# Step 0's sigmoids and the experts' shares as tanh of the half, and one table load moved to the end of the attention

## The chip, the cores and the metric

The kernel runs on the 8 cores of one Trainium2 chip. Every core computes all keys and values, and then the outputs of its own 90 of the 709 tokens of each of 4 sequences. The metric is the device time of the slowest core in microseconds (us).

## The reference

The inputs are 4 images of 196 x 196 and 4 texts of 512 tokens. Patches become tokens, an attention block with layer norms and a GELU MLP follows, and then a mixture of 8 LSTM experts, of which each token uses its top 2.

```python
h = tok_ref(x, W, b, token, pos); h = concatenate([h, txt], axis=1)          # 4 x 709 x 128
h = h + attn_ref(layernorm(h), ...)        # 8 heads, relative bias, exact GELU in the MLP
h = h + ffn_ref(layernorm(h), ...)

# ffn_ref: flat_x has one row for each token; the LSTM runs over the 4 sequences as its 4 steps
logits = flat_x @ router_w + router_b
top_vals, top_idx = top_k(logits, 2)
rw = softmax(top_vals)                     # = sigmoid(gap), sigmoid(-gap) of the two top values
mask = top_idx == arange(E)                # an expert sees a zero row for a token that is not its own
# one expert:
gates = xt @ Wi + h @ Wh + b
i_, f_, g_, o_ = split(gates, 4)
c = sigmoid(f_) * c + sigmoid(i_) * tanh(g_)
h = sigmoid(o_) * tanh(c);  y_t = h @ Wo + bo
y = sum over the 2 chosen experts of rw * mask * y
```

## The kernel before, in words

The program is written engine by engine: each of TensorE (PE), VectorE (DVE), ScalarE (ACT), GpSimd (POOL) and SyncE has its own function, and its instructions run in the order in which that function issues them. Engines meet through semaphores alone (`wait_ge`, `then_inc`). There are two phases, `front_phase` (tokens, norm, attention of all 4 sequences; the closing MLP of sequences 0 and 1 is mixed in) and `expert_phase`, from about 102 us of the profiled core on. The closing of sequences 2 and 3 ("group 1": projection, norm, MLP, norm, routing) runs inside the expert phase, between the experts' work.

The experts' work is 32 units, `UNITS`: step 0 to 3, in each the 8 experts. Unit u is step u // 8, expert u % 8. Units 0 to 7 (step 0) have 91 columns and the gates i, g, o only (the cell starts at zero); units 8 to 15 have 181 columns, units 16 to 23 have 180, units 24 to 31 have 90, all with i, g, f, o. For each unit:

- PE (`unit`, L1430 for the input's part, L1429 for the state's) fills a PSUM bank with the gates. It may run two units ahead of ACT's reads. From unit 8 on it needs the starting state of its expert, `start1_ready` for units 8 to 15.
- ACT (`gate_values`, L1231) applies sigmoid or tanh with the expert's bias, in the order i, g, then `tanh_c` of the unit before (L1238), then the rest.
- POOL (`inputs`) multiplies i and g: L1286 in step 0, where this is the cell itself, L1290 later. POOL also fills starting states (`fill1` L1305, `fill2` L1310), weighs hidden states (`weigh` L1299) and computes the norms' reciprocal roots (`norm_rstd` L119, L122).
- DVE (`forget` L1340, `cell` L1346, `hidden` L1351) does the rest of the cell, and `choose1` (L1335) writes the masked starting state for step 1; `choose2` and `choose3` do so for steps 2 and 3.

Each loop is indexed by u, and a line such as `if u == 7: third_residual(...)` places a piece of group 1's closing in the queue of its engine at that unit. On DVE these are `third_residual` (u = 7), `third_norm` (u = 8), `choose_experts` (u = 10) and `lay_out_routes` (u = 11), all placed before `forget`, `cell` and `choose1` of the same u. On PE they are `turn_tokens`, `route` and `turn_routes` (u = 9, 10, 12). PE's `spread0` and `spread1` (L1453) copy the routes to all partitions for ACT to read.

ACT holds one table of functions at a time. A load (ACT_TABLE_LOAD) stands wherever the next function is not in the loaded one: exp in the attention, gelu in the MLP, sigmoid and tanh in the gates. `keep_busy` (L209) issues matmuls on a constant tile whose result nobody reads.

Of the kernel before, what the change touches and what calls it, by code (L numbers as in the profile page):

```python
# [144 lines left out]
def closing_tensors():  # L145
# [5 lines left out]
        "w2": ([NQ, 2, BG], F32), "chose": ([NQ, 2, B, E], F32), "both": ([NQ, 2, 5, E], F32),  # L151
# [7 lines left out]
    part_ready rest_ready rt_ready rt_turned routes_ready  # L159
# [85 lines left out]
def choice_weights(act, c, S, gr):  # L245

    act.wait_ge(S["gap_ready"], gr + 1)
    act.activation(c["w2"][:, 0, :], c["gap"][:], ACT.Sigmoid)
    act.activation(c["w2"][:, 1, :], c["gap"][:], ACT.Sigmoid, scale=-1.0).then_inc(S["w2_ready"], 1)
# [96 lines left out]
def lay_out_routes(dve, keep, c, S, gr):  # L346
# [38 lines left out]
def front_phase(nc, d, keep, c, C, ps, loads):  # L385
# [5 lines left out]
    with ExitStack() as ctx:  # L391
# [8 lines left out]
            "oT": ([P, 2, NQ], F32), "inv": ([P, NQ], F32), "head_sum": ([P, P], F32), "spare": ([P, 4], F32),  # L400
# [169 lines left out]
        def _(act):  # L570
# [94 lines left out]
            for n in range(N + TURN_LAG + 2):  # L665
# [17 lines left out]
                if n == 21:  # L683
                    gelu(act, keep, c, C, closing_bank, 0, 0)

        @block.gpsimd
        def _(pool):
# [72 lines left out]
            pool.wait_ge(loads["outputs"], 16 * 3)  # L760
            for part in range(3):
# [153 lines left out]
        def _(pe):  # L915
# [188 lines left out]
            keep_busy(pe, keep, ps[:, 2 * BANK:3 * BANK], 6)  # L1104


def expert_phase(nc, d, keep, c, C, ps, loads):
# [11 lines left out]
    with ExitStack() as ctx:  # L1119
# [8 lines left out]
            spread0_psum spread0_read spread1_psum spread1_read gate_psum gate_read ig_ready fc_ready c0_ready c_ready  # L1128
# [93 lines left out]
        def _(act):  # L1222
            def gate_values(u, places):
                if u >= 3:
                    act.wait_ge(S["h_ready"], u - 2)
                for n, g in enumerate(order(u)):
                    if n // 2 != places:
                        continue
                    if n % 2 == 0:
                        act.wait_ge(S["gate_psum"], 2 * u + n // 2 + 1)  # L1230
                    act.activation(gate(u, g), gate_psum(u, g), ACT.Tanh if g == GG else ACT.Sigmoid,  # L1231
                                   bias=keep["b"][:, UNITS[u][1], g:g + 1]).then_inc(S["gate_read"], 1)
# [23 lines left out]
            choice_weights(act, c, C, 0)  # L1256
            for u in range(U):
# [18 lines left out]
                for e in due(u, 2, 3):  # L1276
# [4 lines left out]
        def _(pool):  # L1281
            def inputs(u):
                st, e = UNITS[u]
                pool.wait_ge(S["gate_read"], gates_before(u) + 2)
                if st == 0:
                    pool.tensor_tensor(result(u)[1], gate(u, IG), gate(u, GG), ALU.mult).then_inc(S["c0_ready"], 1)  # L1286
                else:
# [24 lines left out]
            for u in range(U + 1):  # L1312
# [8 lines left out]
                if u == 7:  # L1321
                    norm_rstd(pool, c, C, 5, NQ)
# [5 lines left out]
                for e in due(u, 2, 4):  # L1328
                    fill2(e)

        @block.vector
        def _(dve):
# [55 lines left out]
            for u in range(U + 1):  # L1388
# [28 lines left out]
        def _(pe):  # L1417
# [192 lines left out]
```

## Time and profile before

| what | value |
|---|---|
| three runs | 195.53 us median (194.09 to 196.51) |
| the profiled execution | 195.06 us |
| span of the slowest core, core 7 | 193.0 us |
| spans of the 8 cores | 187.8 to 193.0 us |
| PE busy | 170.0 us, 88% |
| DVE, ACT, POOL busy | 124.8 us, 115.6 us, 76.3 us |

The span of a core reaches from its first to its last instruction; the time of the execution has some 2 us around it (195.06 against 193.0). The page of the profile gives the busy time of each engine and the chain of work that ended last, read back from the last instruction. Of that chain 24% is "issue", 11% POOL and 6% PE, and it doesn't name a bound by itself. The timelines of single engines show where an engine sat idle before an instruction, and who released it. Granted clock is the share of full speed at which TensorE ran.

### The profile page before, as it was taken

To read this page: it belongs to the slowest core of one execution; us is meant where nothing else is said; L and a number is where in the kernel's file an instruction comes from. 1 tells how busy PE (TensorE), PEld (TensorE's weight loads), DVE (VectorE), ACT (ScalarE), POOL (GpSimd) and SP (SyncE) were. 2 spreads that over 40 slices of the span, in tenths; PEclk is the share of its full clock that TensorE was granted. 3 is DMA by queue.
4 is the path that set the end of the run, shared out by engine and by line. 5 is a ranking of instruction groups with operands and counts; after the bars stand their busy time and mean duration, and the time that the engine had idled before them with its cause. 6 is when DMAs were issued, how large, how long until landed. Compare 5 with 4: busy or idle time off the path is not lost. (4 is left out here: it accounts for less than half of the span.)

```text
span 193.0 us, 4465 instructions; the slowest of 8 cores (187.8 to 193.0 us)
## 1 busy us (share of the span) xinstructions
PE 170.0 (88%) x1521; PEld 147.1 (76%) x1521; DVE 124.8 (65%) x444; ACT 115.6 (60%) x314; POOL 76.3 (40%) x164
## 2 busy tenths in 40 slices
PE   7968779797799899999887599879799999999993
PEld 2767656676688798778766598769698888999991
DVE  5005966847774978895587604877858799955343
ACT  0200358497767578478725787656468778756561
POOL 0020867943510380241132504745436355334231
PEclk9999979999999999999999759999979999999999
DMA  6999924899950598910000000000000000000000
GB/s 165 235 314 285 275 71 110 185 228 209 196 103 7 151 211 321 295 54 0 3 0 0 5 0 2 0 0 3 0 0 3 2 13 0 3 0 10 3 0 21
DMA packets 7272, 16.81 MB, mean 87 GB/s; under 512 B 1746, under 2 KB 3426, under 8 KB 6994
## 3 DMA queue, kind: packets, MB, share of 16 engines
q1 hardware_dynamic: 6290, 14.11, 29.0%
q10 hardware_dynamic: 960, 2.43, 4.4%
q8 instruction: 12, 0.20, 0.5%
q14 instruction: 10, 0.08, 0.2%
HBM read 13.44 MB, written 0.18 MB: 71 GB/s over the span
## 5 line engine op out<-in xcount | busy, mean ns | idle before, releaser
L1231 ACT ACTIVATE e_gate<-ps,k_b 128x181 f32<-128x181 f32 (+3 forms) x120 | 39.0, 377 | 18.2 <-PE ps L1430 17.0
L1430 PE MATMUL ps<-k_n2T,k_Wi 128*128 128x90 f32 (+1 forms) x240 | 43.3, 277 | 0.0
L1430 PEld LDWEIGHTS ps<-k_n2T,k_Wi 128*128 128x128 f32 x240 | 39.7, 201 | 0.2
L1429 PE MATMUL ps<-e_start,k_Wh 128*128 128x181 f32 (+1 forms) x128 | 34.0, 348 | 2.6 <-DVE e_start L1335 2.6
L1290 POOL TENSOR_TENSOR e_ig<-e_gate 128x181 f32<-128x181 f32 (+2 forms) x24 | 11.3, 470 | 34.4 <-ACT e_gate L1231 34.4
L1429 PEld LDWEIGHTS ps<-e_start,k_Wh 128*128 128x128 f32 x128 | 19.8, 195 | 5.1 <-DVE e_start L1335 3.3
L673 ACT ACTIVATE f_logits<-f_logits,f_top 120x709 f32<-120x709 f32 x18 | 16.0, 887 | 10.7 <-DVE f_top L854 10.7
L1025 PE MATMUL ps<-f_kS,f_q_hi 128*120 128x512 f32 (+1 forms) x48 | 17.6, 366 | 1.0 <-DMA f_kS<-f_k_lo 1.0
L854 DVE CUSTOM_DVE_ANT_0 f_logits<-ps,f_bias 120x709 f32<-120x709 f32 x18 | 16.0, 894 | 3.6 <-issue 3.6
L1035 PE MATMUL ps<-k_ident,f_logits 120*128 120x120 f32 x108 | 14.8, 268 | 3.4 <-ACT f_shared L657 1.7
L921 PE MATMUL ps<-f_w_tok,f_shared 128*128 128x128 f32 (+5 forms) x120 | 14.8, 280 | 2.7 <-DMA f_shared<-in_patches 2.5
L921 PEld LDWEIGHTS ps<-f_w_tok,f_shared 128*128 128x128 f32 (+5 forms) x120 | 13.7, 166 | 4.4 <-DMA f_shared<-in_patches 3.2
L1035 PEld LDWEIGHTS ps<-k_ident,f_logits 120*128 120x128 f32 x108 | 11.6, 140 | 5.8 <-issue 2.4
L881 DVE COPY f_shared<-ps 128x360 f32<-128x360 f32 x24 | 12.7, 530 | 4.2 <-PE ps L1035 3.8
L582 ACT ACTIVATE k_Wi<-k_Wh,f_shift,f_rstd 128x128 f32<-128x128 f32 x16 | 6.6, 484 | 14.8 <-POOL f_shift L734 14.8
L1025 PE MATMUL ps<-f_kS,f_q_lo 128*120 128x512 f32 (+1 forms) x48 | 14.2, 331 | 0.0
L501 POOL TENSOR_TENSOR f_oT<-f_oT,f_inv 128x90 f32<-128x90 f32 x7 | 2.5, 364 | 27.2 <-DVE f_inv L887 27.1
L1447 PE MATMUL ps<-k_Wo,e_hs 128*90 128x128 f32 x64 | 12.3, 285 | 1.1 <-POOL e_hs L1299 1.0
L1429 PE MATMUL ps<-e_state,k_Wh 128*128 128x90 f32 x64 | 12.1, 271 | 0.0
L657 ACT ACTIVATE f_shared<-ps 128x360 f32<-128x360 f32 x24 | 11.2, 465 | 1.1 <-PE ps L1035 1.0
L801 DVE BATCH_NORM_STATS2 f_stats<-k_Wh 128x6 f32<-128x128 f32 x16 | 3.5, 281 | 12.8 <-DMA k_Wh<-in_text 12.8
L1351 DVE TENSOR_TENSOR e_state<-e_gate,e_tc 128x181 f32<-128x181 f32 (+1 forms) x16 | 7.5, 468 | 5.9 <-ACT e_tc L1238 5.4
(158 smaller groups left out, 370.6 us busy)
## 6 DMA issues: line engine op xcount, KB each, us to landing
k_Wi<-in_Wi SPq DMA_DIRECT2D x1, 2048.0 KB, 10.8
k_Wh<-in_Wh SPq DMA_DIRECT2D x1, 2048.0 KB, 16.8
f_bias<-in_bias SPq DMA_DIRECT2D x6, 332.3 KB, 9.0
f_shared<-in_patches ACTq DMA_DIRECT2D x3, 574.0 KB, 10.7
k_Wh<-in_text SPq DMA_DIRECT2D x4, 384.0 KB, 14.6
f_kS<-f_k_hi SPq DMA_DIRECT2D x8, 177.5 KB, 3.8
f_kS<-f_k_lo SPq DMA_DIRECT2D x8, 177.5 KB, 4.6
k_w_mlp<-in_w_mlp SPq DMA_DIRECT2D x2, 256.0 KB, 7.3
```

The costliest lines, as they stand in the source:

```text
L657: act.activation(probs_at(n, 0), turned_at(0), ACT.Copy).then_inc(S["turned_act"], 1)
L673: act.activation(logits_at(n)[:, 0:T], logits_at(n)[:, 0:T], ACT.Exp, bias=s["top"][:, n:n + 1], scale=-1.0).then_inc(S["exp_done"], 1)
L854: dve.tensor_tensor_reduce(logits_at(n)[:, 0:T], scores_at(n)[:, 0:T], s["bias"][:, n % RT, :], -1.0, HIGHEST, ALU.add, ALU.min, s["top"][ ...
L881: dve.tensor_copy(probs_at(n, 1), turned_at(1)).then_inc(S["turned_dve"], 1)
L921: return pe.matmul(tokens_psum(b, t)[0:m, :], patches[0:rows, b, k, first:first + m], w_tok[0:rows, k, :], start=k == 0, stop=k == PCH - 1)
L1025: ins = pe.matmul(scores_at(n)[:, x:y], q, s["kS"][:, g, b % RING, x:y], start=part == "q_hi", stop=part == "q_lo")
L1035: ins = pe.transpose(turned_at(half)[:, t, :], logits_at(n)[:, k0:k0 + P], keep["ident"][0:ROWS, 0:ROWS])
L1231: act.activation(gate(u, g), gate_psum(u, g), ACT.Tanh if g == GG else ACT.Sigmoid, bias=keep["b"][:, UNITS[u][1], g:g + 1]).then_inc(S["g ...
L1290: pool.tensor_tensor(s["ig"][:, rank(u) % 2, 0:WIDTH[st]], gate(u, IG), gate(u, GG), ALU.mult).then_inc(S["ig_ready"], 1)
L1429: pe.matmul(out, keep["Wh"][:, e, cols], begin(u, H), start=True, stop=False)
L1430: ins = pe.matmul(out[:, 0:x.shape[1]], keep["Wi"][:, e, cols], x, start=st == 0, stop=True)
L1447: ins = pe.matmul(y, s["hs"][:, e, st, :], keep["Wo"][:, e, :], start=False, stop=e == E - 1)
```

## The change

The rewriting uses sigmoid(x) = (1 + tanh(x / 2)) / 2.

- **Step 0's gates.** i and o of units 0 to 7 are computed as tanh with scale 0.5 and half the bias (`b_half`, written once by POOL during the attention). POOL then turns them back: (t + 1) * 0.5 on i before its product, and on o behind it, with a wait of its own in between. `hidden` on DVE waits for o.
- **The shares.** One tanh on ACT in place of two sigmoids, and two small DVE instructions behind it.
- **The table.** The last act of the attention on ACT is a gelu of one element, which loads the table that holds gelu and tanh.
- **Order.** On PE, `mlp_inner` of group 1 now stands before `turn_routes(0)`, on ACT `gelu` before `keep_routes`. `third_residual`, `third_norm`, `choose_experts` and `lay_out_routes` on DVE move behind `choose1` of their u, the last two also one unit later. PE's `turn_tokens`, `route`, `turn_routes` of group 1 and all `spread1` come one unit later, as do ACT's reads of them and `choose2`. `norm_rstd(5)` on POOL moves behind the fills and weighing of u = 7.
- **`keep_busy`.** 7 in place of 6 matmuls at the attention's end, 1 more ahead of `route(0)`, 3 more in unit 1.

The diff, without the lines that declare tensors and semaphores:

```diff
@@ -245,8 +245,7 @@
     act.wait_ge(S["gap_ready"], gr + 1)
-    act.activation(c["w2"][:, 0, :], c["gap"][:], ACT.Sigmoid)
-    act.activation(c["w2"][:, 1, :], c["gap"][:], ACT.Sigmoid, scale=-1.0).then_inc(S["w2_ready"], 1)
+    act.activation(c["half"][:], c["gap"][:], ACT.Tanh, scale=0.5).then_inc(S["w2_ready"], 1)
@@ -353,6 +352,9 @@
     dve.wait_ge(S["w2_ready"], gr + 1)
+    dve.tensor_scalar(c["w2"][:, 0, :], c["half"][:], 0.5, 0.5, ALU.mult, ALU.add)
+    dve.tensor_scalar(c["w2"][:, 1, :], c["half"][:], -0.5, 0.5, ALU.mult, ALU.add).then_inc(S["shares_ready"], 1)
+    dve.wait_ge(S["shares_ready"], gr + 1)
     for k in range(2):
@@ -682,6 +684,8 @@
                     gelu(act, keep, c, C, closing_bank, 0, 0)
+            act.wait_ge(S["eps_ready"], 1)
+            act.activation(s["unused"][:], s["zero"][0:1, 0:1], ACT.Gelu)
@@ -758,6 +762,7 @@
             pool.wait_ge(loads["outputs"], 16 * 3)
+            pool.tensor_scalar(keep["b_half"][:], keep["b"][:], 0.5, None, ALU.mult).then_inc(C["b_half_ready"], 1)
             for part in range(3):
@@ -1101,7 +1106,7 @@
                     mlp_outer(pe, keep, c, C, closing_bank, 0)
-            keep_busy(pe, keep, ps[:, 2 * BANK:3 * BANK], 6)
+            keep_busy(pe, keep, ps[:, 2 * BANK:3 * BANK], 7)
@@ -1228,8 +1233,13 @@
                         act.wait_ge(S["gate_psum"], 2 * u + n // 2 + 1)
-                    act.activation(gate(u, g), gate_psum(u, g), ACT.Tanh if g == GG else ACT.Sigmoid,
-                                   bias=keep["b"][:, UNITS[u][1], g:g + 1]).then_inc(S["gate_read"], 1)
+                    e = UNITS[u][1]
+                    if UNITS[u][0] == 0 and g != GG:
+                        act.activation(gate(u, g), gate_psum(u, g), ACT.Tanh, bias=keep["b_half"][:, e, g:g + 1], scale=0.5
+                                       ).then_inc(S["gate_read"], 1)
+                    else:
+                        act.activation(gate(u, g), gate_psum(u, g), ACT.Tanh if g == GG else ACT.Sigmoid, bias=keep["b"][:, e, g:g + 1]
+                                       ).then_inc(S["gate_read"], 1)
@@ -1254,26 +1264,27 @@
...
             choice_weights(act, c, C, 0)
+            act.wait_ge(C["b_half_ready"], 1)
             for u in range(U):
...
                     tanh_c(u - 1)
-                if u == 10:
+                if u == 11:
                     keep_turned(act, keep, C, bank7, 1)
...
                 if u == 2:
-                    keep_routes(act, keep, C, bank6, 0)
                     gelu(act, keep, c, C, bank7, 1, 0)
                     gelu(act, keep, c, C, bank4, 1, 1)
-                if u == 10:
+                    keep_routes(act, keep, C, bank6, 0)
+                if u == 12:
                     choice_weights(act, c, C, 1)
-                if u == 12:
+                if u == 13:
                     keep_routes(act, keep, C, bank7, 1)
...
                     read_spread0(u - SPREAD0)
-                for e in due(u, 2, 3):
+                for e in due(u, 2, 2):
                     read_spread1(e)
@@ -1283,7 +1294,11 @@
                 if st == 0:
+                    pool.tensor_scalar(gate(u, IG), gate(u, IG), 1.0, 0.5, ALU.add, ALU.mult).then_inc(S["i_ready"], 1)
+                    pool.wait_ge(S["i_ready"], u + 1)
                     pool.tensor_tensor(result(u)[1], gate(u, IG), gate(u, GG), ALU.mult).then_inc(S["c0_ready"], 1)
+                    pool.wait_ge(S["gate_read"], gates_before(u) + 3)
+                    pool.tensor_scalar(gate(u, OG), gate(u, OG), 1.0, 0.5, ALU.add, ALU.mult).then_inc(S["o_ready"], 1)
                 else:
@@ -1318,8 +1333,6 @@
                     norm_rstd(pool, c, C, 4, NQ)
-                if u == 7:
-                    norm_rstd(pool, c, C, 5, NQ)
                 for e in due(u, 1, 3):
@@ -1327,6 +1340,8 @@
                     fill2(e)
+                if u == 7:
+                    norm_rstd(pool, c, C, 5, NQ)
@@ -1348,6 +1363,8 @@
...
                 dve.wait_ge(S["tc_ready"], u + 1)
+                if UNITS[u][0] == 0:
+                    dve.wait_ge(S["o_ready"], u + 1)
                 dve.tensor_tensor(result(u)[0], gate(u, OG), s["tc"][:, u % 2, 0:WIDTH[UNITS[u][0]]], ALU.mult).then_inc(S["h_ready"], 1)
@@ -1390,23 +1407,23 @@
                     second_residual(dve, c, C, bank7, 1)
-                if u == 7:
-                    third_residual(dve, keep, c, C, 1)
-                if u == 8:
-                    third_norm(dve, keep, c, C, 1)
-                if u == 10:
-                    choose_experts(dve, keep, c, C, bank7, 1)
-                if u == 11:
-                    lay_out_routes(dve, keep, c, C, 1)
                 if u in LATER:
...
                     choose1(e)
-                for e in due(u, 2, 3):
+                for e in due(u, 2, 2):
                     choose2(e)
...
                     choose3(e)
+                if u == 7:
+                    third_residual(dve, keep, c, C, 1)
+                if u == 8:
+                    third_norm(dve, keep, c, C, 1)
+                if u == 11:
+                    choose_experts(dve, keep, c, C, bank7, 1)
+                if u == 12:
+                    lay_out_routes(dve, keep, c, C, 1)
                 for st in range(2):
@@ -1476,6 +1493,7 @@
...
             turn_tokens(pe, keep, C, bank5, 0, c["n2"], 2, C["n2_turned"])
+            keep_busy(pe, keep, bank4, 1)
             route(pe, keep, C, bank6, 0)
```

Three places of the instruction order matter below. On ACT, at the start of the expert phase up to the first units of step 0 (k_n2T is the turned input, c_gel the MLP's inner values, e_gate the gates), it was before:

```order
L242 ACTIVATE k_n2T<-ps 128x2x90
L248 ACT_TABLE_LOAD
L248 ACTIVATE c_w2<-c_gap 90x2
L249 ACTIVATE c_w2<-c_gap 90x2
L1231 ACTIVATE e_gate<-ps,k_b 128x91 x3
...
L255 ACTIVATE k_rtT<-ps 32x180
L236 ACT_TABLE_LOAD
L236 ACTIVATE c_gel<-ps,k_cols 128x180 x4
L1231 ACT_TABLE_LOAD
```

and it is now, from the attention's last rows to the same gelu, and at the first unit of step 1:

```order
L688 ACT_TABLE_LOAD
L688 ACTIVATE f_unused<-f_zero 1x1
...
L242 ACTIVATE k_n2T<-ps 128x2x90
L248 ACTIVATE c_half<-c_gap 90x2
...
L236 ACTIVATE c_gel<-ps,k_cols 128x180 x4
L254 ACTIVATE k_rtT<-ps 32x180
...
L1241 ACT_TABLE_LOAD
L1241 ACTIVATE e_gate<-ps,k_b 128x181 x2
```

Three loads have gone from this stretch; one stands ahead of it and one at unit 8. On POOL, at unit 6 of step 0, one L1286 stood between a fill and the norm. Now, from the fill of u = 5 to unit 7:

```order
L1320 COPY e_start1<-e_start1 128x2x90
L1297 TENSOR_SCALAR e_gate<-e_gate 128x91
L1299 TENSOR_TENSOR e_start1<-e_gate 128x91
L1301 TENSOR_SCALAR e_gate<-e_gate 128x91
L119 TENSOR_TENSOR c_veps<-c_mom,c_eps 90x2
L122 TENSOR_TENSOR c_rstd<-c_veps,c_minus_half 90x2
L1320 COPY e_start1<-e_start1 128x2x90
L1314 TENSOR_TENSOR e_hs<-e_start1,e_w 128x90
L1297 TENSOR_SCALAR e_gate<-e_gate 128x91
```

Each unit of step 0 has three POOL instructions where it had one. On DVE, `lay_out_routes` of group 1 (it begins with c_if8) came right behind `hidden` of unit 10. Now it comes behind this, all of u = 12:

```order
L1368 TENSOR_TENSOR e_state1<-e_gate,e_tc 128x181
L1355 TENSOR_TENSOR e_fc<-e_start1,e_gate 128x181
L1361 TENSOR_TENSOR e_state1<-e_fc,e_ig 128x181
L101 MEMSET e_spare 1x1
L1350 COPY_PREDICATED e_start1<-e_mask,e_start1 128x2x90
L347 CAST c_if8<-c_i8 90x16
```

Three instructions of unit 12's cell and its `choose1` now stand ahead of the layout on which PE's `turn_routes` waits.

## Rows read from the trace of the kernel before

**Rows 1.** Spans and mean granted clock, a core whose clock never fell.

```profile
core 1: 187.8 us, clock 1.000
```

**Rows 2.** Windows of core 7: stretch, length, busy time (instructions) by engine, granted clock, DMA.

```profile
108.00:112.00 4.00, 2.82 (x11) 2.69 (x11) 1.34 (x5) 3.53 (x10) 2.19 (x4) 0.54 0.01 2
...
138.00:143.00 5.00, 4.76 (x23) 4.29 (x24) 2.34 (x9) 3.19 (x12) 1.70 (x4) 0.66 0.00 0
```

**Rows 3.** ACT's timeline on core 7: start, duration, instruction, idle time before it.

```profile
104.00 1.28 ACT L248 ACT_TABLE_LOAD   x1
...
107.02 0.50 ACT L228 ACTIVATE c_x1T<-ps,k_cols 128x180 f32<-128x180 f32 x1 [0.75 <-PE ps L183]
...
109.87 1.28 ACT L236 ACT_TABLE_LOAD   x1
111.17 0.71 ACT L236 ACTIVATE c_gel<-ps,k_cols 128x180 f32<-128x180 f32 x2
...
113.08 1.28 ACT L1231 ACT_TABLE_LOAD   x1
```

**Rows 4.** PE's timeline on core 7.

```profile
109.18 0.33 PE L222 MATMUL ps<-k_ident_b,c_rt 90*32 90x90 bf16 x2 [1.52 <-DVE c_rt L377]
109.44 2.77 PE L192 MATMUL ps<-c_x1T,k_w_mlp 128*128 128x180 f32 x8
...
119.96 0.57 PE L1429 MATMUL ps<-e_start,k_Wh 128*128 128x181 f32 x2 [0.26 <-DVE e_start L1335]
...
127.70 0.57 PE L1429 MATMUL ps<-e_start,k_Wh 128*128 128x181 f32 x2 [0.98 <-DVE e_start L1335]
...
130.94 0.57 PE L1429 MATMUL ps<-e_start,k_Wh 128*128 128x181 f32 x2
...
137.01 0.38 PE L222 MATMUL ps<-k_ident_b,c_rt 90*32 90x90 bf16 x5 [0.78 <-DVE c_rt L377]
...
138.24 0.57 PE L1429 MATMUL ps<-e_start,k_Wh 128*128 128x181 f32 x2 [0.63 <-DVE e_start L1335]
...
142.73 0.57 PE L1429 MATMUL ps<-e_start,k_Wh 128*128 128x181 f32 x2
```

**Rows 5.** PE's timeline on core 1, at full clock.

```profile
107.64 1.49 PE L192 MATMUL ps<-c_x1T,k_w_mlp 128*128 128x180 f32 x8
...
116.41 0.57 PE L1429 MATMUL ps<-e_start,k_Wh 128*128 128x181 f32 x2 [0.56 <-DVE e_start L1335]
...
134.70 0.57 PE L1429 MATMUL ps<-e_start,k_Wh 128*128 128x181 f32 x2 [0.63 <-DVE e_start L1335]
...
137.20 0.44 PE L1453 MATMUL ps<-k_rtT,k_pick 32*128 32x180 bf16 x3
137.57 0.57 PE L1429 MATMUL ps<-e_start,k_Wh 128*128 128x181 f32 x2
```

**Rows 6.** L503 on POOL and DVE (min/median/max ns), POOL groups (busy, mean), one timeline row.

```profile
L503 POOL TENSOR_SCALAR k_att<-f_oT,k_b_v x7: 514/518/620, 56.4 to 98.4; 128x90 f32<-128x90 f32 x7
L503 DVE TENSOR_SCALAR k_att<-f_oT,k_b_v x1: 267/267/267, 101.8 to 101.8; 128x90 f32<-128x90 f32 x1
...
L1286 POOL TENSOR_TENSOR e_start<-e_gate 128x91 f32<-128x91 f32 x8 | 2.8, 351 | 9.4 <-ACT e_gate L1231 9.4
...
L122 POOL TENSOR_TENSOR c_rstd<-c_veps,c_minus_half 90x2 f32<-90x2 f32 x6 | 4.2, 708 | 0.5
...
109.17 0.86 POOL L276 TENSOR_TENSOR c_x1b<-c_x1b,c_shift 90x256 f32<-90x256 f32 x1
```

**Rows 7.** DVE's timeline on core 7: third residual's first and last, then unit 11's cell.

```profile
120.75 0.75 DVE L304 SCALAR_TENSOR_TENSOR c_yn<-c_r,c_mom,k_rows 90x128 f32<-90x128 f32 x2
...
122.70 0.24 DVE L112 BATCH_NORM_AGGREGATE c_mom<-c_stats 90x2 f32<-90x6 f32 x2
...
136.88 0.33 DVE L1340 TENSOR_TENSOR e_fc<-e_start,e_gate 128x181 f32<-128x181 f32 x1
...
138.08 0.34 DVE L1351 TENSOR_TENSOR e_state<-e_gate,e_tc 128x181 f32<-128x181 f32 x1
```

More of the change, by code:

```diff
@@ L150, in closing_tensors @@
         "v8": ([NQ, BG, 8], F32), "i8": ([NQ, BG, 8], U32), "if8": ([NQ, BG, 8], F32), "gap": ([NQ, BG], F32),
-        "w2": ([NQ, 2, BG], F32), "chose": ([NQ, 2, B, E], F32), "both": ([NQ, 2, 5, E], F32),
+        "w2": ([NQ, 2, BG], F32), "half": ([NQ, BG], F32), "chose": ([NQ, 2, B, E], F32), "both": ([NQ, 2, 5, E], F32),
         "wk": ([NQ, 2, BG, E], F32), "w": (by_e, F32), "rt": ([NQ, max(RT_PLACES), RT_ROWS], BF16), **norm_tiles(BG),
@@ L158 @@
     y_scaled h1_ready n2_turned n2T_ready route_psum lg_ready tops_ready gap_ready places_ready w2_ready step
-    part_ready rest_ready rt_ready rt_turned routes_ready
+    part_ready rest_ready rt_ready rt_turned routes_ready b_half_ready shares_ready
 """
@@ L399, in front_phase @@
             "bias": ([ROWS, RT, T], F32), "logits": ([ROWS, 3, TPAD], F32), "top": ([ROWS, B * RT], F32),
-            "oT": ([P, 2, NQ], F32), "inv": ([P, NQ], F32), "head_sum": ([P, P], F32), "spare": ([P, 4], F32),
+            "oT": ([P, 2, NQ], F32), "inv": ([P, NQ], F32), "head_sum": ([P, P], F32), "spare": ([P, 4], F32), "unused": ([1, 1], F32),
             "zero": ([P, PLACES], F32), "less_mean": ([P, 2, PLACES], F32), "shift": ([P, 2, PLACES], F32), **norm_tiles(PLACES),
@@ L1127, in expert_phase @@
         S = semaphores(nc, ctx, """
-            spread0_psum spread0_read spread1_psum spread1_read gate_psum gate_read ig_ready fc_ready c0_ready c_ready
+            i_ready o_ready spread0_psum spread0_read spread1_psum spread1_read gate_psum gate_read ig_ready fc_ready c0_ready c_ready
             tc_ready h_ready filled1 start1_ready filled2 chosen start2_ready start3_ready hs0_ready hs1_ready hs2_ready hs3_ready y_psum out_ready stored
@@ L1487, in _ @@
                 if u == 1:
+                    keep_busy(pe, keep, bank4, 3)
                     turn_tokens(pe, keep, C, bank7, 1, c["x1n"], 3, C["x_turned"])
                 if u == 2:
-                    turn_routes(pe, keep, c, C, bank6, 0)
                     mlp_inner(pe, keep, c, C, bank7, 1, 0)
                     mlp_inner(pe, keep, c, C, bank4, 1, 1)
+                    turn_routes(pe, keep, c, C, bank6, 0)
                 if u == 4:
                     mlp_outer(pe, keep, c, C, bank7, 1)
-                if u == 9:
+                if u == 10:
                     turn_tokens(pe, keep, C, bank7, 1, c["n2"], 4, C["n2_turned"])
-                if u == 10:
+                if u == 11:
                     route(pe, keep, C, bank7, 1)
-                if u == 12:
+                if u == 13:
                     turn_routes(pe, keep, c, C, bank7, 1)
@@ L1502, in _ @@
                     spread0(u - SPREAD0)
-                for e in due(u, 2, 3):
+                for e in due(u, 2, 2):
                     spread1(e)
@@ L1515, in build @@
             "n2T": ([P, B, ZW + 1], F32), "rtT": ([RT_ROWS, 2, max(RT_PLACES), NQ], BF16),
-            "Wi": ([P, E, 4 * HID], F32), "Wh": ([P, E, 4 * HID], F32), "Wo": ([P, E, HID], F32), "b": ([P, E, 4], F32),
+            "Wi": ([P, E, 4 * HID], F32), "Wh": ([P, E, 4 * HID], F32), "Wo": ([P, E, HID], F32), "b": ([P, E, 4], F32), "b_half": ([P, E, 4], F32),
             "bo": ([3 * E, HID], F32), "bo_p": ([3 * E, 3, HID], BF16),
```

## The prediction, made before the changed kernel was run

> **What bounds the kernel now.** I read the head of the page first: the profiled execution took 195.06 us, of which the span of core 7 is 193.0. The median of the runs shown is 195.53, 0.5 above it. All sums below are made against 195.06. Then I read the list of cores. Core 1 ran at full clock and needed 187.8 [rows 1], so core 7 lost time to a lower clock. The windows show where: core 7 was granted 0.54 from 108 to 112 us and 0.66 from 138 to 143 [rows 2]. That is the 1.2 GHz level for most of the first stretch and much of the second. Both came after PE had waited: 1.52 ahead of the routes' turn at 109.18, and 0.78 and 0.63 at 137.01 and 138.24 [rows 4].
>
> PE's timelines price both. From the MLP's first matmul to unit 8 core 7 takes 119.96 - 109.44 = 10.52, and core 1 takes 116.41 - 107.64 = 8.77. The first fall costs 1.75. From unit 13 to unit 14 core 7 takes 142.73 - 138.24 = 4.49, core 1 137.57 - 134.70 = 2.87. The second costs 1.62 [rows 4, 5].
>
> From unit 14 on no idle time is printed ahead of PE's units: PE alone sets the end, and a time won before unit 14 is won at the end. So the whole question is when unit 14 starts. It is 142.73 now [rows 4].
>
> **The table loads.** Each is 1.28 [rows 3]. The one at 104.00 ends at 105.28, about when the gap that its sigmoid needs is ready, so it hides and its removal is worth nothing. The two at 109.87 and 113.08 hold up everything behind them in ACT's queue. The load at the attention's end falls where ACT is idle: of the 3.5 ahead of the turned input it takes 1.3, and costs nothing. If that cover were gone it would cost 1.28. The one at unit 8 stands between unit 7's reads and unit 8's first gate. Below, POOL is later than ACT there, so I cost it at nothing, and at 1.28 if POOL were fast.
>
> No drain shows beside a load: the gelu starts at 111.17, 0.02 after the load [rows 3]. The Trainium skill (ScalarE: Activation LUTs, What ACT_TABLE_LOAD costs) adds some 1.4 us of draining to every switch, 2.66 in all. By it the load left at unit 8 would be 2.66 on ACT and the forecast up to 1.4 later; the trace has no room for it.
>
> **Start of step 0.** The scaled tokens are written at 107.02 + 0.50 = 107.52 [rows 3], and PE is through with unit 2 at 109.18 - 1.52 = 107.66 [rows 4]. So the MLP's inner matmuls start at 107.7, not 109.44, and take 1.49 at full clock [rows 5]. The routes need two more small DVE instructions and a wait, an estimate of 0.3 (bounds 0.15 and 0.5), so they are ready at 109.5 and PE waits some 0.3 for them, not 1.52. The gelus begin behind unit 2's gates at about 109.3, not 111.17, and ACT reaches unit 3's gates at 110.9, not at 113.08 + 1.28 = 114.36 [rows 3]. The PE stretch of core 1 (8.77, in it a wait of 0.56 [rows 5]) put at 107.7, with 0.3 for the routes, has PE ready for unit 8 at 116.2. The added fillers (4 matmuls in the expert phase) fill waits that exist, and I cost them at nothing, at most 0.1.
>
> **POOL takes over.** In step 0 POOL now does 2s + 0.35 for each unit: two scalings s and the product [rows 6]. No row shows s. The nearest is TENSOR_SCALAR with a per-partition operand on POOL, 0.52 to 0.62; the same one on DVE takes 0.27 [rows 6]. I take 0.45, nearer to POOL's, with ends 0.27 and 0.62. The Trainium skill (GPSIMD Engine Reference, Engine selection) sends elementwise work to VectorE but says that with one input GpSimd is roughly at line rate. By it s is near DVE's 0.27.
>
> With s = 0.45 a unit is 1.25. The residual's two instructions hold POOL until 110.9 (they ended at 109.17 + 0.86 = 110.03 [rows 6], and now come behind the three instructions of units 0 and 1, not behind one each). Units 2 to 5 end at 110.9 + 4 x 1.25 = 115.9, the first fill (as long as a product, 0.35) at 116.3, `choose1` 0.37 later: unit 8 starts at 116.7. Behind it: unit 6 (1.25), the norm (0.71 [rows 6] and some 0.4 ahead of it), fill and weighing (0.7), unit 7 (1.25), fill and weighing (0.7): 121.3. The second norm then waits for the third residual, which starts on DVE behind `choose1(1)` at 119.4 and lasts 122.94 - 120.75 = 2.2 [rows 7]: 121.6, so the norm ends at 122.7. Only then comes unit 8's product (0.5), the cell and `choose1(2)` (0.8). **Unit 10 starts at 124.0, against 127.70** [rows 4]. PE waits there some 2 us, where it waited 0.98. With s = 0.27 the residual still holds the chain and it is 123.4; with 0.62, 12 scalings of 0.17 more, less the 0.3 of waiting, make 125.7.
>
> **From unit 10 to 14.** Unit 10 to 11 took 3.24 with `route` in it [rows 4]; with `turn_tokens` instead it is about 3.1, and unit 11 to 12 now has the 3.24. So units 11 and 12 start at 127.1 and 130.35. Now `turn_routes`: before, it ran 137.01 - 130.94 = 6.07 after unit 11's start, of which PE waited 0.78 [rows 4]. Shifted by one unit the count starts at unit 12, but the layout now stands behind `forget`, `cell` and `choose1` of unit 12. Those three of unit 11 took 138.08 - 136.88 = 1.2 [rows 7]. With 0.3 for the shares the turn comes 7.57 after unit 12: 137.9, a wait of 2.3 in place of 0.78. The 0.63 ahead of unit 13 goes, since its `choose1` now precedes the layout. Unit 14 starts at 138.25. One group of `spread1`, 0.44 [rows 5], moves from ahead of it to behind, so it counts as 138.7.
>
> **The sum:** 142.73 - 138.7 = 4.0 us gained if the clock holds: 191.0. The first fall probably goes with its cause (PE idles little up to unit 8). But waits of 2 us at unit 10 and 2.3 at the turn stand where smaller ones preceded a fall, and the slowest of 8 cores decides. I count one fall, 1.62: **192.6 us**.
>
> **Rivals.**
>
> - *The clock holds* on the slowest core: 191.0, and 190.4 with s at its low end. For it: core 1 passed 0.56, 0.78 and 0.63 without a fall. Against: the new waits are longer. 0.27.
> - *The clock falls twice*, at unit 10 and at the turn: 192.6 + 1.75 = 194.4. 0.13.
> - *The scalings are as cheap on POOL as on DVE*: s = 0.27 [rows 6], unit 10 at 123.4, and with one fall 192.0. For it: a scaling reads one tensor, the product two. Against: POOL's own row at 0.52. 0.10. This is where the rule of the Trainium skill's GPSIMD Engine Reference cited above would lead.
> - *POOL becomes step 0's bound and the kernel is slower.* Place: units 2 to 7. Each 0.1 on s costs 12 x 0.1 = 1.2. The forecast's gain of 2.5 is gone at s = 0.66, just above POOL's slowest row (0.62); from there the kernel is slower than before: at s = 0.85 the time is 192.6 + 4.8 = 197.4, at 1.0 it is 199.2. For it: POOL's `pow` takes 0.71 for 2 columns [rows 6], so an operation can be dear there. Against: POOL's multiplies and adds of some 90 columns in these rows take 0.35 to 0.62. 0.08, most of it near 196 to 197.
> - *The loads were never in the way*, because PE's clock and the routes set step 0: the gain is only what the order gives, about 1, less 1.5 at the turn: 195.5. 0.04.
> - The forecast itself: 0.38.
>
> **The numbers.** The likeliest case gives 192.6. The range takes in the cheap and clean end (190.3) and two falls with s a little dearer (195.4). What a measurement of this kernel can tell from no change is 2%, 3.9 us: under 191.6 is faster, over 199.4 slower. Faster: the clean case (0.27), a part of the cheap one and of the forecast (0.05), 0.32. Slower: the far end of the POOL case and anything unforeseen, 0.06. Within 2%: 0.62.
>
> **What would show it.** Right: two loads fewer inside the expert phase, one at unit 8; the MLP's inner matmuls 1.7 us sooner against the turned input; POOL busy without a break from about unit 3 to unit 9; the wait of some 2 us ahead of unit 10, released by DVE's `choose1` with POOL's norm and product before it; the wait of some 2.3 at `turn_routes` of group 1; no fall of the clock ahead of unit 8. Wrong: s outside 0.27 to 0.62, PE not the bound behind unit 14 because `choose2` now has one unit less of lead, or a slowest core whose clock fell in another place than these two.

## The result, and the profile after

The changed kernel takes 197.2 us (median of 20 runs), the kernel before 195.35 (20 runs). The ratio is 1.009, its 95% interval 1.006 to 1.012: slower by 0.9%, where 192.6 was forecast, and outside the range. The profiled execution took 197.36, the one before 195.06. Medians are of all runs of a kernel; ratios, here and below, use only the fast runs, those in which no half of the chip ran slow and which lie within 1.5% of that kernel's fastest (17 of 20 here, 3 of 6 in e3 and e6, 4 of 12 in e7), and set them against runs of the kernel before made beside them.

The list of cores shows a spread that the span of the slowest hides: core, span, mean granted clock.

```profile
core 1: 191.7 us, clock 0.982
...
core 3: 188.5 us, clock 0.997
...
core 5: 195.5 us, clock 0.952
```

To compare cores and kernels I take away what happens before the change. ACT's copy of the turned input (L242 in both kernels) starts between 101.4 and 105.4 us, in every kernel of this study, and from there on a core has its own expert phase. Its length is the span less the start of that copy. On core 3 of the changed kernel it is 188.5 - 103.54 = **84.96**, on core 5 195.5 - 104.42 = **91.08**. The kernel before has 187.8 - 101.95 = 85.85 on core 1 [rows 1] and 193.0 - 103.66 = 89.34 on core 7. So on a core whose clock holds, the change wins 0.9 us. On the slowest core it loses 1.7, and the rest of the difference between the two profiled executions is where that core's phase began (104.42 against 103.66).

PE on core 3, at full clock (start, duration, instruction, idle time before it), answers to [rows 4, 5]:

```profile
107.37 1.49 PE L192 MATMUL ps<-c_x1T,k_w_mlp 128*128 128x180 f32 x8
108.90 0.26 PE L222 MATMUL ps<-k_ident_b,c_rt 90*32 90x90 bf16 x2
...
115.55 0.57 PE L1446 MATMUL ps<-e_start,k_Wh 128*128 128x181 f32 x2 [0.18 <-DVE e_start L1350]
...
123.32 0.57 PE L1446 MATMUL ps<-e_start,k_Wh 128*128 128x181 f32 x2 [2.02 <-DVE e_start L1350]
...
126.21 0.57 PE L1446 MATMUL ps<-e_start,k_Wh 128*128 128x181 f32 x2
...
137.38 0.38 PE L222 MATMUL ps<-k_ident_b,c_rt 90*32 90x90 bf16 x5 [2.63 <-DVE c_rt L379]
137.69 0.57 PE L1446 MATMUL ps<-e_start,k_Wh 128*128 128x181 f32 x2
...
143.44 0.57 PE L1446 MATMUL ps<-e_start,k_Wh 128*128 128x180 f32 x2
```

These are, in this order, the MLP's inner matmuls and the turn of group 0's routes with no wait, unit 8, unit 10 behind a wait of 2.02, unit 11, the turn of group 1's routes behind a wait of 2.63, and units 14 and 16. The same places on core 5:

```profile
124.21 0.57 PE L1446 MATMUL ps<-e_start,k_Wh 128*128 128x181 f32 x2 [2.04 <-DVE e_start L1350]
...
128.42 0.81 PE L1446 MATMUL ps<-e_start,k_Wh 128*128 128x181 f32 x2
...
139.84 0.56 PE L222 MATMUL ps<-k_ident_b,c_rt 90*32 90x90 bf16 x5 [2.63 <-DVE c_rt L379]
140.32 0.97 PE L1446 MATMUL ps<-e_start,k_Wh 128*128 128x181 f32 x2
...
145.75 0.97 PE L1446 MATMUL ps<-e_start,k_Wh 128*128 128x181 f32 x2
...
150.40 0.57 PE L1446 MATMUL ps<-e_start,k_Wh 128*128 128x180 f32 x2
```

The waits have the same length and the same releaser on both cores. What differs stands behind them. From unit 10 to unit 11 core 5 takes 4.21, core 3 2.89. From unit 14 to unit 16 it is 10.08 against 5.75: the clock stays down for nearly two units, and the first pair of matmuls of a unit takes 0.97 in place of 0.57. Windows of 1 us give core 5 a granted clock of 0.50, the 1.2 GHz level, in each one from 140 to 149. Longer windows say the same (stretch, length, busy time of PE, weight load, DVE, ACT and POOL, granted clock, DMA), core 5 twice, then core 3:

```profile
124.21:138.00 13.79, 12.96 (x84) 11.71 (x84) 9.12 (x40) 9.01 (x32) 6.86 (x17) 0.88 0.01 1
138.00:154.00 16.00, 14.16 (x74) 12.48 (x74) 8.59 (x32) 7.08 (x22) 4.60 (x11) 0.68 0.01 2
...
137.00:153.00 16.00, 15.62 (x117) 13.63 (x118) 12.60 (x39) 11.81 (x39) 6.84 (x15) 1.00 0.01 2
```

The eight expert phases of the changed kernel are 84.96, 86.51, 86.54, 86.58, 88.13, 88.16, 88.20 and 91.08: steps of about 1.6, and one of 3. Seven of eight cores fell at least once. Before they are 85.57, 85.66, 85.85, 88.21, 88.74, 88.74, 89.29 and 89.34. In these two executions the mean is the same, 87.5 against 87.7. The kernel's time is the slowest core's, and that is where the change is worse. In 10 of the 17 runs that were compared, the slowest core had a mean clock of 0.953 or less.

### The profile page after: what moved, and what is told of

Same layout as the page of the kernel before. It is cut to its first block and busy times, and to the rows that moved or that the text cites. A ratio compares the mean times of both kernels' runs of the same rounds, so it can differ in the third digit from the quotient of the medians.

```text
span 195.5 us, 4504 instructions; the slowest of 8 cores (188.5 to 195.5 us)
## 1 busy us (share of the span) xinstructions
PE 174.6 (89%) x1526; PEld 151.0 (77%) x1526; DVE 123.9 (63%) x448; ACT 114.3 (58%) x312; POOL 81.0 (41%) x181
## 5 line engine op out<-in xcount | busy, mean ns | idle before, releaser
L1241 ACT ACTIVATE e_gate<-ps,k_b 128x181 f32<-128x181 f32 (+3 forms) x104 | 34.8, 383 | 20.5 <-PE ps L1447 19.4
L1447 PEld LDWEIGHTS ps<-k_n2T,k_Wi 128*128 128x128 f32 x240 | 40.2, 202 | 0.3
L1446 PE MATMUL ps<-e_start,k_Wh 128*128 128x181 f32 (+1 forms) x128 | 36.9, 374 | 2.2 <-DVE e_start L1350 2.2
L1305 POOL TENSOR_TENSOR e_ig<-e_gate 128x181 f32<-128x181 f32 (+2 forms) x24 | 11.3, 470 | 39.6 <-ACT e_gate L1241 39.6
L1446 PEld LDWEIGHTS ps<-e_start,k_Wh 128*128 128x128 f32 x128 | 21.7, 212 | 4.9 <-DVE e_start L1350 2.6
L1030 PE MATMUL ps<-f_kS,f_q_hi 128*120 128x512 f32 (+1 forms) x48 | 17.6, 367 | 1.0 <-DMA f_kS<-f_k_lo 1.0
L926 PEld LDWEIGHTS ps<-f_w_tok,f_shared 128*128 128x128 f32 (+5 forms) x120 | 16.2, 191 | 2.8 <-DMA f_w_tok<-in_tok_W 2.7
L926 PE MATMUL ps<-f_w_tok,f_shared 128*128 128x128 f32 (+5 forms) x120 | 16.5, 308 | 1.8 <-DMA f_shared<-in_patches 1.8
L503 POOL TENSOR_TENSOR f_oT<-f_oT,f_inv 128x90 f32<-128x90 f32 x7 | 2.5, 364 | 26.9 <-DVE f_inv L892 26.9
```

The source lines that it names most:

```text
L926: return pe.matmul(tokens_psum(b, t)[0:m, :], patches[0:rows, b, k, first:first + m], w_tok[0:rows, k, :], start=k == 0, stop=k == PCH - 1)
L1030: ins = pe.matmul(scores_at(n)[:, x:y], q, s["kS"][:, g, b % RING, x:y], start=part == "q_hi", stop=part == "q_lo")
L1305: pool.tensor_tensor(s["ig"][:, rank(u) % 2, 0:WIDTH[st]], gate(u, IG), gate(u, GG), ALU.mult).then_inc(S["ig_ready"], 1)
L1446: pe.matmul(out, keep["Wh"][:, e, cols], begin(u, H), start=True, stop=False)
L1447: ins = pe.matmul(out[:, 0:x.shape[1]], keep["Wi"][:, e, cols], x, start=st == 0, stop=True)
```

## The experiments

Theory A: at full clock the change does what its parts promise, and the two waits it makes or lengthens (2.0 at unit 10, 2.6 at the turn) let the clock fall behind them. Theory B: work on POOL and DVE is what costs. "Phase" below is the expert phase as defined above, read for each core of the profiled execution. "Shortest" is the range of the cores that paid for no fall. In all but two kernels their clock held. Two cores of the kernel before (85.57 and 85.66) and one of e7 (86.88) did fall, behind unit 8, and the waits that follow took it up.

| kernel | median us | ratio to before (95%) | shortest phases | cores over them by more than 0.5 | longest phase |
|---|---|---|---|---|---|
| before | 195.35 | | 85.6 to 85.9 | 5 | 89.34 |
| changed | 197.2 | 1.009 (1.006 to 1.012) | 84.96 | 7 | 91.08 |
| e1 both waits filled | 191.7 | 0.983 (0.980 to 0.986) | 84.9 to 85.0 | 0 | 85.00 |
| e5 turn's wait filled | 193.47 | 0.994 (0.988 to 1.000) | 84.9 to 85.0 | 6 | 89.41 |
| e3 norm later | 192.7 | 0.984 (0.977 to 0.991) | 83.3 | 6 | 86.54 |
| e6 late order undone | 194.7 | 0.990 (0.985 to 0.995) | 84.5 | 5 | 89.19 |
| e7 late order alone | 197.96 | 1.006 (1.001 to 1.011) | 86.7 to 86.9 | 6 | 92.52 |
| e2 tanh part alone | 194.23 | 0.998 (0.994 to 1.002) | 85.7 | 4 | 90.16 |
| e13 no new fillers | 197.85 | 1.011 (1.005 to 1.017) | 84.95 | 7 | 91.09 |
| e14 as e1, sigmoids | 194.17 | 0.993 (0.990 to 0.997) | 86.2 to 86.3 | 1 | 87.92 |
| e9 before, filled | 193.05 | 0.990 (0.984 to 0.996) | 85.8 to 85.9 | 2 | 86.85 |
| e10 as e6, filled | 191.43 | 0.981 (0.975 to 0.987) | 84.4 to 84.5 | 0 | 84.54 |
| e11 norm later, turn filled | 190.21 | 0.972 (0.966 to 0.977) | 83.3 to 83.4 | 0 | 83.37 |
| e12 layout split | 189.92 | 0.971 (0.966 to 0.976) | 83.3 to 83.5 | 0 | 83.54 |

### Is it the clock? e1 and e5

```diff
+                if u == 10:
+                    keep_busy(pe, keep, bank7, 7)
                 if u < U:
                     unit(u)
 ...
                 if u == 13:
+                    pe.wait_ge(S["spread0_read"], E - 1)
+                    keep_busy(pe, keep, bank5, 9)
                     turn_routes(pe, keep, c, C, bank7, 1)
```

The added wait holds the fillers back until ACT has read the bank that they write.

> The changed kernel with 7 filler matmuls ahead of unit 10 and 9 ahead of the turn of group 1's routes (about 0.28 us each, no work changed), so that PE is busy where it waited 2.0 and 2.6. Theory A (at full clock the change is some 0.7 us faster; the two waits make the clock fall, up to twice on the slowest core): the waits keep their length, the falls behind them go, every core stands near the 188.5 of core 3, the slowest at 190 to 191, the time 191.5 to 193, 0.98 to 0.99 of before. Theory B (the time is lost in slower work on POOL and DVE, whatever the clock): 197 to 199, as the changed kernel or a little slower, 1.01 to 1.02.

PE on core 5 of it:

```profile
121.16 1.69 PE L209 MATMUL ps<-k_still 128*128 128x512 bf16 x7
...
123.27 0.57 PE L1446 MATMUL ps<-e_start,k_Wh 128*128 128x181 f32 x2 [0.42 <-DVE e_start L1350]
...
134.52 2.11 PE L209 MATMUL ps<-k_still 128*128 128x512 bf16 x9
...
137.33 0.38 PE L222 MATMUL ps<-k_ident_b,c_rt 90*32 90x90 bf16 x5 [0.70 <-DVE c_rt L379]
```

Unit 10 starts 19.8 after that core's L242 with and without fillers, the turn 33.8. No work is faster. All eight phases are 84.9 to 85.0, and the median drops by 5.5 us, 197.2 to 191.7. Theory A is shown, and Theory B is out as a cause of the loss: the matmuls added do nothing but occupy PE.

e5 has the second half of that edit alone.

> The changed kernel with the 9 filler matmuls at the turn of group 1's routes alone; unit 10 still waits 2.0 with PE idle. Theory A: no fall behind the turn on any core, some cores still fall behind unit 10 (clock 0.88 there) and pay 1.6; no core pays over 1.7 in the expert phase; 192.5 to 194.5, 0.985 to 0.995 of before. Rival (the fall at unit 10 is what matters, the one at the turn its consequence): falls go on at the turn, 195 or more.

No core fell behind the turn (granted clock 1.00 from 34 to 48 us after L242 on all eight). Six fell behind unit 10. Two of them paid 2.9 and 4.4, where I had expected at most 1.7. So each wait has falls of its own, and one of them can be long behind either.

### Which part of the order makes the waits? e3, e6, e7

Unit 10 first. On core 3 of the changed kernel, POOL, and behind the "..." DVE:

```profile
120.00 0.37 POOL L119 TENSOR_TENSOR c_veps<-c_mom,c_eps 90x2 f32<-90x2 f32 x1 [0.64 <-DVE c_mom L112]
120.45 0.69 POOL L122 TENSOR_TENSOR c_rstd<-c_veps,c_minus_half 90x2 f32<-90x2 f32 x1
121.11 0.50 POOL L1305 TENSOR_TENSOR e_ig<-e_gate 128x181 f32<-128x181 f32 x1
...
121.72 1.14 DVE L1361 TENSOR_TENSOR e_state<-e_fc,e_ig 128x181 f32<-128x181 f32 x1 [1.40 <-POOL e_ig L1305]
122.79 0.48 DVE L1350 COPY_PREDICATED e_start<-e_mask,e_start 128x180 f32<-128x180 uint16 x1
```

Unit 8's product (L1305) stands in POOL's queue behind a norm that waits for DVE. e3 moves the norm's two instructions behind that product.

```diff
                 if u < U:
                     inputs(u)
+                if u == 8:
+                    norm_rstd(pool, c, C, 5, NQ)
 ...
-                if u == 7:
-                    norm_rstd(pool, c, C, 5, NQ)
```

> The changed kernel with one edit: POOL does the second norm's two instructions (L119, L122 of norm 5) right behind unit 8's product instead of ahead of it. Theory A (waits of over 2 us make the falls; unit 10's comes from the product standing behind that norm): the wait of 2.03 ahead of unit 10 shrinks to under 0.6, no core falls there, the expert phase at full clock is 1 to 1.7 shorter than 84.96, the fall behind the turn stays on most cores; 193 to 195, 0.985 to 1.00 of before. Rival: the time won at unit 10 comes back as a longer wait at the turn, since layout and turn hang on the third norm: expert phase 84.5 to 85 at full clock, falls at the turn longer, 195 to 197.

Core 3, POOL, then PE at unit 10 and at the turn:

```profile
119.18 0.49 POOL L1305 TENSOR_TENSOR e_ig<-e_gate 128x181 f32<-128x181 f32 x1
119.86 0.37 POOL L119 TENSOR_TENSOR c_veps<-c_mom,c_eps 90x2 f32<-90x2 f32 x1 [0.18 <-DVE c_mom L112]
...
121.08 0.57 PE L1446 MATMUL ps<-e_start,k_Wh 128*128 128x181 f32 x2
...
135.62 0.38 PE L222 MATMUL ps<-k_ident_b,c_rt 90*32 90x90 bf16 x5 [2.64 <-DVE c_rt L379]
```

The wait ahead of unit 10 is gone, and one of 0.40 is left ahead of unit 11. The turn's wait keeps its length, and everything up to it is 1.6 earlier: 83.3 at full clock. Six cores still fall, now behind the turn. The median came out 0.3 under the expected 193; in the profiled execution the falls were short ones of 1.6 on all but one core.

e6 puts group 1's residual, norm, choice and layout back ahead of `forget`, the second norm on POOL back ahead of the fills of u = 7, and turns and spreads a unit earlier, as before; the tanh part, step 0's order and the fillers stay.

> The changed kernel with the tail half of its reordering undone: third residual, third norm, expert choice and layout of group 1 ahead of forget, cell and choose1 again, turn of the tokens, route, turn of the routes and the spreads one unit earlier, as before. The tanh part, the loads and the fillers stay. Theory A: the turn waits some 0.8 to 1.2 instead of 2.6, so that one fall is rarer; unit 10 waits 1 to 2.5 still; 193 to 195.5, 0.985 to 1.00 of before. Theory B (POOL's extra work is what costs): no gain against the changed kernel, 196.5 to 198, 1.005 to 1.015.

PE on its core 3: units 9 and 10, and the turn.

```profile
118.24 0.57 PE L1446 MATMUL ps<-e_start,k_Wh 128*128 128x181 f32 x2 [1.43 <-DVE e_start L1350]
...
122.66 0.57 PE L1446 MATMUL ps<-e_start,k_Wh 128*128 128x181 f32 x2 [0.98 <-DVE e_start L1350]
...
132.70 0.38 PE L222 MATMUL ps<-k_ident_b,c_rt 90*32 90x90 bf16 x5 [1.50 <-DVE c_rt L379]
```

The waits add up to about the same (1.43, 0.98, 1.50, and 0.33 ahead of unit 13), cut smaller. The turn's wait is longer than the 0.8 to 1.2 I expected. At full clock this order is 0.46 faster than the changed kernel's, 84.50 against 84.96, and fewer cores fall, five, all of them behind the turn. The late half of the reordering is a loss in the tanh kernel.

e7 is that half alone on the kernel before:

> The kernel before with only the tail half of the reordering done (group 1's residual, norm, choice and layout behind choose1, turns and spreads a unit later), with sigmoids, four loads and the old fillers. Theory A (the layout behind choose1 makes the long wait at the turn, and this makes the fall): 196 to 198.5, 1.00 to 1.02 of before, with a wait of 2 to 2.6 at the turn. Theory B: the order by itself costs nothing, 0.99 to 1.00 of before.

The turn waits 2.53, the phase at full clock grows from 85.7 to 86.7 or more, and core 4 fell three times (0.72, 0.76 and 0.88 in the windows from 0 to 12, 20 to 34 and 34 to 48 us after L242) and has the longest phase of the study, 92.52. This half alone is slower than before, 1.006 (1.001 to 1.011).

### What the tanh part is worth: e2, e14, e13

e2 is the kernel before with the tanh part alone.

> The kernel before with only the tanh part done (step 0's gates and the shares as tanh of the half with POOL's scalings, the load at the attention's end), in the old order and with the old fillers. Theory A: two loads of 1.28 leave step 0, the routes' turn still waits as long, so a fall in step 0 stays possible; 193.5 to 196, 0.99 to 1.00 of before. Theory B: POOL's 16 scalings make it slower, 196.5 to 198, 1.005 to 1.015.

Unit 8 starts 13.2 after L242 where core 1 of before has 14.5, yet unit 14 starts at 35.5 against 35.6: two waits (1.44 ahead of unit 9, 1.50 at the turn) eat it. At full clock it is worth 0.1, next to nothing, in the old order. Four of its cores still fell in step 0, where the turn of group 0's routes waits up to 1.45.

e14 is e1 with the sigmoids back.

> The filled changed kernel (7 fillers ahead of unit 10, 9 at the turn) with the tanh part alone undone: sigmoids on ACT, two loads in step 0, no scalings on POOL. What it is behind the 84.96 of the expert phase at full clock is what the tanh part is worth. The prediction's reading (the two loads of 1.28 hold up ACT's queue, but unit 10 is set by POOL's norm and DVE): unit 8 starts 1 to 2.5 later, unit 10 0 to 0.7 later, expert phase 85 to 85.7, 191.7 to 193.5. Rival (the loads stand in the chain to the third norm, so unit 10 is later by both): expert phase 86.5 to 87.5, 193.5 to 195.

Core 7: the two loads, PE's wait for the gelus, and the third residual.

```profile
109.39 1.28 ACT L236 ACT_TABLE_LOAD   x1
112.18 1.28 ACT L1231 ACT_TABLE_LOAD   x1
...
112.05 1.98 PE L200 MATMUL ps<-k_w_mlp,c_gel 128*90 128x128 f32 x16 [0.96 <-ACT c_gel L236]
...
119.36 0.79 DVE L304 SCALAR_TENSOR_TENSOR c_yn<-c_r,c_mom,k_rows 90x128 f32<-90x128 f32 x2
```

Its phase is 190.1 - 103.82 = 86.28, 1.3 behind e1. That lies between what I had put down for the two readings and nearer the rival's. The residual starts 15.5 after L242, against 117.62 - 103.54 = 14.1 on core 3 of the changed kernel. The loads do stand in the chain to the third norm, and of their 2.56 some 1.5 reaches unit 10, which starts 21.3 after L242 against e1's 19.8. The fillers are not what delays it: its `choose1` ends at 124.95 on this core, and it starts at 125.08. So the tanh part is worth 1.3 in this order and next to nothing in the old one.

e13 takes the change's own fillers out.

> The changed kernel with its own three additions of fillers taken out again (6 matmuls at the attention's end, none ahead of the route, none in unit 1); everything else as changed. If those fillers are what kept the clock up in step 0, some cores fall between the turned input and unit 8 (a clock near 0.7 there) and pay 1.5 to 2 before unit 8: 198 to 200. If the shorter waits alone did it (the prediction's reading: the fall goes with its cause, the wait of 1.52 at the routes' turn), no core falls there and the time is that of the changed kernel, 196.5 to 197.5.

No core fell between L242 and unit 8, and the phases are those of the changed kernel. The fall of step 0 went with the wait at the routes' turn, which neither kernel has; the change's own fillers bring nothing that shows. The median, 197.85, is 0.35 over what I expected for this case, with an interval that holds the changed kernel's. Its compared runs and those of the kernel before made beside them bear out on more than one execution that the change costs the slowest core: the spans of the eight cores have a mean of 191.3 against 191.0, and the slowest core's is 195.0 against 193.3.

### Fillers without the change, and a version that beats both: e9, e10, e11, e12

e9 fills the waits of the kernel before: 5 ahead of the turn of group 0's routes, 3 each ahead of unit 9, of the turn of the tokens and of the turn of group 1's routes, 2 behind that one, and the change's own.

> The kernel before, its sigmoids, loads and order untouched, with fillers at every wait of PE: the three places of the change (7 at the attention's end, 1 ahead of the route, 3 in unit 1), 5 ahead of the turn of group 0's routes, 3 ahead of unit 9, 3 ahead of the turn of the tokens, 3 ahead of the turn of group 1's routes, 2 behind it. Theory A (nearly all that can be won is the clock): every core's expert phase is 85.7 to 86.0, 192 to 193.3, 0.98 to 0.988 of before; what the tanh part and the new order are worth beyond fillers is then the difference to the filled changed kernel, 0.7 to 1. Rival: the fillers only help together with the tanh part, 0.99 to 1.00.

The phase is 85.8 to 85.9 on six cores. Two still fell between 12 and 20 us after L242 (0.79), behind the wait of 0.55 ahead of unit 8, and paid 1.0. In the kernel before, two cores fell in the same place and paid nothing. Unit 9 on core 1 of e9, with the fillers ahead of it, and on core 0 of before:

```profile
121.33 0.82 PE L209 MATMUL ps<-k_still 128*128 128x512 bf16 x3
121.99 0.47 PE L1429 MATMUL ps<-e_start,k_Wh 128*128 128x181 f32 x2
...
121.27 0.57 PE L1429 MATMUL ps<-e_start,k_Wh 128*128 128x181 f32 x2
```

That is 19.3 after L242 (102.72 there) against 18.6 (102.64). After a fall the wait that a filler was meant for is already used up, and the filler delays the unit behind it. By their middle values fillers alone win 1.0% of the 1.7% that fillers and change win together (0.990 and 0.983), though the intervals are too wide to fix the share.

> The changed kernel with its tail reordering undone and fillers at the waits that are left: 5 ahead of unit 9 (1.43), 3 in unit 9's slot ahead of the turn of the tokens, 5 ahead of the turn of the routes (1.50), 1 behind it. Theory A: no fall anywhere in the expert phase, which is 84.5 to 84.8 on every core as on the unfallen cores without the fillers; 190.8 to 192, 0.975 to 0.985 of before. Theory B (fillers are not free, as PE has no slack): 0.3 to 1 longer, 85 to 85.5 a core, 192 to 193.

Phases 84.4 to 84.5 on all eight, and no price for the fillers: the phase at full clock is that of e6. e11 joins e3's move of the norm with e5's fillers at the turn:

> The changed kernel with the second norm behind unit 8's product (unit 10 no longer waits 2) and 9 fillers at the turn of group 1's routes. Theory A: no fall, expert phase 83.3 on every core, 190 to 191.3, 0.972 to 0.982 of before. If it is over 84 on some cores, a fall has another cause than these two waits.

Phases 83.30 to 83.37 on all eight, 190.21 us, **0.972 (0.966 to 0.977)** of before. It beats both kernels.

> As e11_norm_and_turn, but the layout of group 1's routes is cut in two: the masks (2.1 on DVE) right behind the choice in slot 11, the shares (1.9) ahead of forget in slot 12, where the whole of 3.8 stood behind choose1 of slot 12; 3 fillers ahead of the turn and 2 behind it in place of 9. From the trace of e3_norm_later: the turn comes 1.5 to 1.9 sooner, unit 14 then waits for its choose1, together 0.7 to 1.2 sooner. Expert phase 82.1 to 82.7, 189 to 190.7, 0.967 to 0.978. Rival (DVE has no slack in slots 11 to 13, what one block gives another takes): 83.2 to 84, no gain on e11_norm_and_turn.

Core 1, PE at the turn of group 0's routes in step 0 and at that of group 1's, then DVE's `choose1` for unit 14:

```profile
108.91 0.26 PE L222 MATMUL ps<-k_ident_b,c_rt 90*32 90x90 bf16 x2 [0.74 <-DVE c_rt L386]
...
134.62 0.38 PE L222 MATMUL ps<-k_ident_b,c_rt 90*32 90x90 bf16 x5 [0.84 <-DVE c_rt L386]
...
135.14 0.36 DVE L1357 COPY_PREDICATED e_start<-e_mask,e_start 128x180 f32<-128x180 uint16 x1
```

The turn comes at 134.62 - 102.86 = 31.8 after L242, 0.4 sooner than e3's 32.2 and not 1.5. Unit 14 then waits for its `choose1`, which ends at 135.50, and there is no gain on e11: the rival's number, but not its reason alone. The split also orders the layout of group 0 anew, and the turn of those routes in step 0 now waits 0.74, where e11 has no wait. So every unit from 8 to 12 is 0.7 later than in e11 (unit 12 at 25.0 after L242 against 24.3). From unit 12 to unit 14 e12 takes 7.7 and e11 8.2: the split wins 0.5 there, short of the 0.7 to 1.2 expected, and loses it in step 0. The split of group 1 alone was not run.

## Why the prediction was wrong

**The sum at full clock: right.** It had 4.0 us against core 7 of before, that is a phase of 89.34 - 4.0 = 85.3, or 84.7 with cheap scalings. Measured: 84.96.

**The MLP's inner matmuls 1.7 sooner, no fall ahead of unit 8: right.** They start 3.8 after L242 against 109.44 - 103.66 = 5.8, and e13 shows that the shorter wait did it. The routes caused no wait at all, where 0.3 was forecast.

**The scalings: mis-sized.** I took s = 0.45 from POOL's row with a per-partition operand. On core 3, all scalings of i, and the one of unit 5:

```profile
L1297 POOL TENSOR_SCALAR e_gate<-e_gate x8: 277/280/369, 105.9 to 117.5; 128x91 f32<-128x91 f32 x8
...
113.57 0.28 POOL L1297 TENSOR_SCALAR e_gate<-e_gate 128x91 f32<-128x91 f32 x1 [0.43 <-ACT e_gate L1241]
```

0.28 us, at the rival's 0.27 [rows 6]. The rule of the Trainium skill (GPSIMD Engine Reference, Engine selection), that with one input GpSimd is roughly at line rate, agrees with this 0.28; the 0.52 of [rows 6], also with one input, against DVE's 0.27 does not. POOL was not busy without a break, as I had written among the signs: ahead of unit 5 it waited 0.43 for ACT's gates. Unit 10 came 19.8 after L242; I had 124.0 - 103.66 = 20.3. Unit 8 came 12.0 after L242, where I had 116.7 - 103.66 = 13.0. Two errors met in unit 10. POOL's norm ended 120.45 + 0.69 - 103.54 = 17.6 after L242, where I had 122.7 - 103.66 = 19.0. From there to unit 10 it took 2.2 and not 1.3, as DVE's cell instruction alone took 1.14. That my sum with s = 0.27 gives 123.4 - 103.66 = 19.7 is in part luck.

**The loads.** Two fewer inside the expert phase, as forecast: the three of step 0 are gone, and one stands at unit 8. Here it is, with unit 8's first gates behind it:

```profile
116.92 1.28 ACT L1241 ACT_TABLE_LOAD   x1 [0.31 <-PE ps L1447]
118.22 0.71 ACT L1241 ACTIVATE e_gate<-ps,k_b 128x181 f32<-128x181 f32 x2
```

0.02 between them. The drain of 1.4 that the Trainium skill gives (ScalarE: Activation LUTs, What ACT_TABLE_LOAD costs) does not show here either. The reading that POOL alone sets unit 10 was half wrong, as e14 showed.

**The waits: right, the second 0.3 short.** Forecast 2 at unit 10 through POOL's norm and product, and 2.3 at the turn; they are 2.02 and 2.63.

**The falls: the step that failed.** "I count one fall, 1.62". The slowest core paid 91.08 - 84.96 = 6.12: 1.6 behind unit 10 and 4.5 behind the turn. Two things were wrong in it. I gave two falls 0.13, though the kernel before shows two on core 7, and the slowest of eight cores is mostly one that fell more than once. And I priced a fall by one unit, 1.62, as if that were its size; it can last two. The rival "the clock falls twice" had the mechanism. By it the phase is 85.3 + 1.62 + 1.75 = 88.7, 2.4 short of 91.08: the second fall cost 2.8 more than a unit's, and the path at full clock was 0.3 shorter than my sum.

What stays open: why, behind one and the same wait, one core's clock falls not at all, another's for a unit and another's for two. The length of the wait alone does not decide. e2 and e6 both wait 1.43 or 1.44, about 0.98 and 1.50 at the same places, and one core of eight fell behind the turn in e2, while in e6 five did. And the 0.55 ahead of unit 8 preceded falls on two cores each of before and e9 and on one each of e7 and e14, while no core of e1 fell behind its 0.42 and 0.70.

## What to carry to other kernels

Where PE is the bound, read each core from a common point, at full clock and below it: a schedule change has two effects, the path at full clock and the falls, and the slowest core shows only their sum. A wait of PE costs its own length and, on the unlucky core, some twice that again (4.4 behind 2.0 in e5, 4.5 behind 2.6 in the changed kernel). Before an order is judged, put matmuls on a constant tile into its long waits: here they cost a core at full clock nothing and were worth 2.6% on the changed kernel and 1% on the one before. They are not free behind a fall, as e9 shows.

## What the runs showed of the hardware

- Behind waits of 2.0 and 2.6 with PE idle, the granted clock fell to the 1.2 GHz level on seven of eight cores; with the same waits filled but for 0.42 and 0.70, on none.
- Behind one wait a fall cost a core of the changed kernel 1.6, 3.2 or 4.5 us.
- The same fall behind unit 8 (granted clock 0.79 over 8 us) cost nothing where PE waits of 0.76 and 0.99 followed (before), and 1.0 where these were filled (e9).
- On POOL, a scaling of 128x91 by two constants took 0.28, while 128x90 with a per-partition operand takes 0.52 [rows 6].
